# Two transformer decoder layers: layer-1 values as one f32 product per chunk, keys of both head groups in one block

### Which function is being tuned?

```python
# 16 heads of 8; encoder context enc: 16 x 1500 x 96, mask enc_mask: 16 x 1500
x = x + self_attention(layernorm(x), causal, tgt_mask) @ proj_w + proj_b
h = layernorm(x)
q = (h @ q_w + q_b)            # 56 x 128
k = (enc @ k_w + k_b)          # 1500 x 128
v = (enc @ v_w + v_b)          # 1500 x 128
attn = softmax(where(enc_mask, -inf, q k^T / sqrt(8)))     # per head
x = x + (attn v) @ out_w + out_b
h = layernorm(x)
x = x + gelu(h @ mlp1_w + mlp1_b) @ mlp2_w + mlp2_b
```

### What does the change do?

Values: GpSimd adds `c_hi` and `c_lo` back to an f32 context `c_f` during layer 0's cross attention, `c_lo` having a zero row for the constant 1 (two ScalarE copies near the start), and each value chunk is one f32 product. Keys: one block holds all 128 features, so there are 6 blocks of three passes; ScalarE writes the high parts of both groups as two 64-row copies and, for the last four blocks, an f32 copy of all 128 rows; the low parts are subtracted by VectorE for blocks 0 and 1 and by GpSimd for blocks 2 to 5, as two 64-row halves each. The fillers have a new order on every engine, the penalties of the self attention move ahead of the third layer norm's transpose, and at the start the column constants are loaded ahead of the identity.

```diff
-KEY_BANKS = (3, 6, 4, 4, 5, 5, 4, 5, 2, 6, 3, 5)
-KEY_BUFS = 4
-VALUE_BANKS = (7, 3, 1, 4, 3, 5)
+KEY_BANKS = (5, 3, 4, 5, 3, 5)
+BY_DVE = 2
+VALUE_BANKS = (3, 7, 3, 4, 4, 2)
+CONTEXT_AT = ((0,), (1, 2, 3), (4, 5), ())
...
-        k_f = [ctxa[i // 2][:, :, :].rearrange("p n c -> p (n c)")[0:SLOT, i % 2 * BLK:(i % 2 + 1) * BLK]
-               for i in range(KEY_BUFS)]
+        k_f = [ctxa[i // 2][:, :, :].rearrange("p n c -> p (n c)")[:, i % 2 * BLK:(i % 2 + 1) * BLK]
+               for i in range(B * NB - BY_DVE)]
...
+            c_f = [middle.enter_context(nc.sbuf_tensor(f"c_f{b}", [ONE + 1, T], F32)) for b in range(B)]
...
+            act.dma_start(cols[:, :], a["cols"]).then_inc(sem("cols_in"), 16)
             act.dma_start(ident[:, :], a["ident"]).then_inc(sem("ident_in"), 16)
-            act.dma_start(cols[:, :], a["cols"]).then_inc(sem("cols_in"), 16)
...
-                        pe.wait_ge(*upto("keys.lo", NB * (u + 1)))
                         pe.wait_ge(*upto("ca1.qk", u + 1))
                     if u + 1 < UNITS:
                         pe.wait_ge(*upto(n + ".qhi", queries_before(layer, u + 1)))
+                if layer == 1 and u < B and c % PB == 0:
+                    keys_ready_pe(pe, u * NB + c // PB)
...
+                if g % NC == BY_POOL[-1]:
+                    for i in CONTEXT_AT[g // NC]:
+                        context_f_pool(pool, i)
...
         def first_maxima1_pe(pe):
-            pe.wait_ge(*upto("keys.f", 9))
+            pe.wait_ge(*upto("vals.done", B * NB))
             context_queries1_pe(pe, 0, 0)
-            values_chunk_pe(pe, 3, (2, 3))
+            keep_clock_pe(pe, 0, PAIR_CLOCK)
             pe.wait_ge(*upto("ca1.qhi", 1))
-            pe.wait_ge(*upto("vals.done", 3))
             for k in range(MAXIMA // 2):
                 if k == 1:
                     pe.wait_ge(*upto("ca1.qs", 2))
-                    pe.wait_ge(*upto("keys.f", 10))
                 first_maxima_pe(pe, 1, k)
                 if k == 0:
-                    keys_pe(pe, 11)
-                elif k == 1:
-                    pe.wait_ge(*upto("keys.f", 11))
-                    values_chunk_pe(pe, 4, (0, 1))
+                    pe.wait_ge(*upto("keys.lo", 2 * BY_DVE))
+                    keys_pe(pe, 4)
                 elif k == 2:
-                    pe.wait_ge(*upto("keys.f", 12))
+                    pe.wait_ge(*upto("keys.f", 2))
                     context_queries1_pe(pe, 0, 1)
-                    values_chunk_pe(pe, 4, (2,))
                 elif k == 3:
                     context_queries1_pe(pe, 1, 0)
-                    values_chunk_pe(pe, 4, (3,))
-                    pe.wait_ge(*upto("vals.done", 4))
                     context_queries1_pe(pe, 1, 1)
                 elif k == 4:
                     first_scores_pe(pe, 1, 0)
                     pe.wait_ge(*upto("ca1.qlo", 1))
-                    values_chunk_pe(pe, 5, (0,))
-                else:
-                    values_chunk_pe(pe, 5, (1,))
+                    keys_pe(pe, 5)
+                elif k == 5:
                     for c in range(1, AHEAD):
                         first_scores_pe(pe, 1, c)
-            values_chunk_pe(pe, 5, (2, 3))
             shift_pe(pe, 1, 0)
             keep_clock_pe(pe, 7, PAIR_CLOCK)
...
         def key_block(i):
-            u, k = i // NB, i % NB
-            return u, u // B, u % B, slice(k * BLK, (k + 1) * BLK)
+            b, k = i // NB, i % NB
+            return b, slice(k * BLK, (k + 1) * BLK)
+
+        def key_rows(i, e):
+
+            b, at = key_block(i)
+            return k_hl[half(e), e * B + b, at], k_hl[half(1 - e), e * B + b, at]
 
         def keys_pe(pe, i):
-            u, e, b, at = key_block(i)
+            b, at = key_block(i)
             if i == 0:
                 pe.wait_ge(*upto("keys.w_hi", 2))
                 pe.wait_ge(*upto("keys.w_lo", 1))
             dst = ps[:, KEY_BANKS[i], 0:BLK]
-            pe.matmul(dst, k_wr[0:C, 0, e, :], c_lo[b][:, at], start=True, stop=False)
-            pe.matmul(dst, k_wr[:, 1, e, :], c_hi[b][0:QKB + 1, at], start=False, stop=False)
-            pe.matmul(dst, k_wr[:, 0, e, :], c_hi[b][0:QKB + 1, at], start=False, stop=True
+            pe.matmul(dst, k_wr[0:C, 0, :], c_lo[b][0:C, at], start=True, stop=False)
+            pe.matmul(dst, k_wr[:, 1, :], c_hi[b][0:QKB + 1, at], start=False, stop=False)
+            pe.matmul(dst, k_wr[:, 0, :], c_hi[b][0:QKB + 1, at], start=False, stop=True
                       ).then_inc(sem("keys.T"), 1)
 
         def keys_act(act, i):
-            u, e, b, at = key_block(i)
             act.wait_ge(*upto("keys.T", i + 1))
-            act.copy(k_hl[:, u, at], ps[:, KEY_BANKS[i], 0:BLK]).then_inc(sem("keys.hi"), 1)
-            if i >= KEY_BUFS:
-                act.wait_ge(*upto("keys.lo", i - KEY_BUFS + 1))
-            act.copy(k_f[i % KEY_BUFS], ps[0:SLOT, KEY_BANKS[i], 0:BLK]).then_inc(sem("keys.f"), 1)
+            for e in range(2):
+                act.copy(key_rows(i, e)[0], ps[half(e), KEY_BANKS[i], 0:BLK]).then_inc(sem("keys.hi"), 1)
+            if i >= BY_DVE:
+                act.copy(k_f[i - BY_DVE], ps[:, KEY_BANKS[i], 0:BLK]).then_inc(sem("keys.f"), 1)
+
+        def keys_dve(dve, i, e):
+            high, low_ = key_rows(i, e)
+            dve.wait_ge(*upto("keys.hi", 2 * i + e + 1))
+            dve.tensor_tensor(low_, ps[half(e), KEY_BANKS[i], 0:BLK], high.bitcast(F32), ALU.subtract
+                              ).then_inc(sem("keys.lo"), 1)
 
         def keys_pool(pool, i):
-            u, e, b, at = key_block(i)
-            pool.wait_ge(*upto("keys.hi", i + 1))
-            pool.wait_ge(*upto("keys.f", i + 1))
-            pool.tensor_tensor(k_hl[0:SLOT, u, at], k_f[i % KEY_BUFS], k_hl[0:SLOT, u, at].bitcast(F32), ALU.subtract
-                               ).then_inc(sem("keys.lo"), 1)
-
+            pool.wait_ge(*upto("keys.f", i - BY_DVE + 1))
+            for e in range(2):
+                high, low_ = key_rows(i, e)
+                if i == BY_DVE and e == 0:
+                    pool.wait_ge(*upto("ca1.qm", UNITS))
+                else:
+                    pool.wait_ge(*upto("keys.lo_pool", 2 * (i - BY_DVE) + e))
+                pool.tensor_tensor(low_, k_f[i - BY_DVE][half(e), :], high.bitcast(F32), ALU.subtract
+                                   ).then_inc(sem("keys.lo_pool"), 1)
+
+        def keys_ready_pe(pe, i):
+            if i < BY_DVE:
+                pe.wait_ge(*upto("keys.lo", 2 * (i + 1)))
+            else:
+                pe.wait_ge(*upto("keys.lo_pool", 2 * (i - BY_DVE + 1)))
+
+
+        def context_f_pool(pool, i):
+            b, k = i // NB, i % NB
+            at = slice(k * BLK, (k + 1) * BLK)
+            pool.wait_ge(*upto("sa0.o", 2))
+            pool.wait_ge(*upto("c_lo", B * NB))
+            pool.wait_ge(*upto("c_lo_row", B))
+            pool.tensor_tensor(c_f[b][:, at], c_hi[b][0:ONE + 1, at].bitcast(F32), c_lo[b][:, at].bitcast(F32), ALU.add
+                               ).then_inc(sem("c_f"), 1)
 
         def values_chunk_pe(pe, i, chunks):
 
             b, k = i // NB, i % NB
+            if i == 0 and chunks[0] == 0:
+                pe.wait_ge(*upto("c_f", B * NB))
             for j in chunks:
                 keys = slice((PB * k + j) * KP, (PB * k + j + 1) * KP)
-                dst = ps[0:KP, VALUE_BANKS[i], j * D:(j + 1) * D]
-                pe.matmul(dst, c_hi[b][0:ONE + 1, keys].bitcast(F32), v_w[:, :], start=True, stop=False)
-                mm = pe.matmul(dst, c_lo[b][:, keys].bitcast(F32), v_w[0:C, :], start=False, stop=True)
+                mm = pe.matmul(ps[0:KP, VALUE_BANKS[i], j * D:(j + 1) * D], c_f[b][:, keys], v_w[:, :],
+                               start=True, stop=True)
...
             pe.wait_ge(*upto("pen_s", 1))
-            pe.wait_ge(*upto("x_copied", 3))
-            pe.wait_ge(*upto("vals.done", 1))
+            pe.wait_ge(*upto("ff0.u", FB))
+            pe.wait_ge(*upto("vals.done", 2))
...
-                    pe.wait_ge(*upto("keys.f", 5))
-                    keys_pe(pe, 5)
+                    keys_pe(pe, 1)
...
-            for i in range(3):
-                keys_pool(pool, i)
             ln_pool(pool, "ln3")
             biased_pool(pool, "sa1", 3, 3)
-            for i in (3, 4):
-                keys_pool(pool, i)
-            for i in range(5, 8):
-                keys_pool(pool, i)
             ln_pool(pool, "ln4")
             biased_pool(pool, "ca1", 4, 4)
             masked_query1_pool(pool, 0)
             low_query1_pool(pool, 0)
             masked_query1_pool(pool, 1)
-            keys_pool(pool, 8)
             low_query1_pool(pool, 1)
             for u in range(B, UNITS):
                 masked_query1_pool(pool, u)
-            for i in range(9, UNITS * NB):
+            for i in range(BY_DVE, B * NB):
                 keys_pool(pool, i)
+            pool.wait_ge(*upto("keys.lo_pool", 2 * (B * NB - BY_DVE)))
             for u in range(B, UNITS):
```

(143 more changed lines are left out.)

2 lines of the change are left out of this document (1 added, 1 removed).

### What did one profiled run look like?

One profiled execution on the slowest core, in us unless ns is written; L12 is line 12 of the kernel. 1 busy time (PEld: TensorE's weight loads), 2 busy tenths in 40 slices (PEclk: granted clock), 3 DMA queues, 4 the chain that ended last, 5 costly groups with the idle time before them and its releaser, 6 DMA issues.

```text
span 215.6 us, 3864 instructions; the slowest of 8 cores (213.9 to 215.6 us)
## 1 busy us (share of the span) xinstructions
PE 199.5 (93%) x1506; PEld 160.3 (74%) x1506; DVE 117.0 (54%) x216; ACT 134.3 (62%) x260; POOL 74.9 (35%) x83
## 2 busy tenths in 40 slices
PE   0498979899999999999999999999999999999995
PEld 0485967678788788888877975898766667677694
DVE  4038676788676566732232458439675774750031
ACT  6236366497788776687966864767556645546522
POOL 7601066984224423322550862549900000000010
PEclk9999999999999999999999999999999999999999
DMA  4999770000000000000000000000000000000000
GB/s 103 291 306 320 175 282 3 2 5 2 0 3 0 0 0 3 0 0 0 0 5 0 0 0 3 0 0 5 0 0 3 0 3 0 5 0 3 0 3 12
DMA packets 3458, 8.28 MB, mean 38 GB/s; under 512 B 784, under 2 KB 1408, under 8 KB 3440
## 3 DMA queue, kind: packets, MB, share of 16 engines
q1 hardware_dynamic: 3152, 7.95, 11.9%
q10 hardware_dynamic: 288, 0.08, 0.2%
HBM read 7.97 MB, written 0.07 MB: 37 GB/s over the span
## 4 chain that ended last, share of the span: by engine, by line
PE 81%; DVE 11%; DMA 3%; ACT 2%; issue 1%; POOL 0%; ACTq 0%; DVEq 0%; POOLq 0%
PE ps L614 8%; PE ps L518 7%; PE ps L672 5%; PE ps L607 5%; PE ps L604 4%; PE ps L652 4%; PE ps L654 4%; PE ps L605 4%; PE ps L653 4%; DVE pmax L545 3%; DMA cols<-in_cols 3%; PE ps L346 3%; DVE pmax L538 3%; PE ps L1101 2%; PE ps L1100 2%; PE ps L290 2%
## 5 line engine op out<-in xcount | busy, mean ns | idle before, releaser
L624 ACT ACTIVATE pT<-ps 125x448 f32<-125x448 f32 x80 | 42.9, 546 | 26.8 <-PE ps L614 25.1
L545 DVE TENSOR_REDUCE pmax<-ps 112x1 f32<-112x500 f32 (+1 forms) x66 | 43.2, 677 | 21.5 <-PE ps L518 21.5
L632 POOL TENSOR_TENSOR p_lo<-pT,p_hi 125x448 fp32r<-125x448 f32 x20 | 23.8, 1188 | 41.2 <-ACT p_hi L628 41.2
L628 ACT CAST p_hi<-pT 125x448 fp32r<-125x448 f32 x48 | 27.3, 569 | 1.4
L317 POOL TENSOR_TENSOR rstd<-var,neg_half 128x1 f32<-128x1 f32 x6 | 3.3, 557 | 70.6 <-DVE var L299 70.6
L518 PE MATMUL ps<-c_hi,q_hi 99*112 99x500 f32 (+1 forms) x66 | 26.2, 402 | 0.9
L632 DVE TENSOR_TENSOR p_lo<-pT,p_hi 125x448 fp32r<-125x448 f32 x28 | 18.2, 650 | 12.3 <-ACT p_hi L628 11.9
L607 PE MATMUL ps<-qk_hi,k_hl 128*125 128x448 f32 x48 | 19.0, 400 | 0.0
L614 PE MATMUL ps<-q_lo,c_hi 99*125 99x448 f32 x48 | 17.9, 373 | 0.4 <-ACT q_lo L593 0.4
L604 PE MATMUL ps<-q_lo,c_hi 96*125 96x448 f32 x48 | 18.2, 380 | 0.0
L652 PE MATMUL ps<-p_hi,cv_hi 125*97 125x448 f32 x48 | 17.7, 369 | 0.1
(11 more groups left out here) (195 smaller groups left out, 408.9 us busy)
## 6 DMA issues: line engine op xcount, KB each, us to landing
ctxa<-in_ctx SPq DMA_DIRECT2D x2, 594.0 KB, 11.1
full<-in_full SPq DMA_DIRECT2D x1, 631.0 KB, 13.8
sa_wq<-in_sa_wq SPq DMA_DIRECT2D x1, 512.0 KB, 6.7
sa_wk<-in_sa_wk SPq DMA_DIRECT2D x1, 512.0 KB, 7.8
sa_wv<-in_sa_wv SPq DMA_DIRECT2D x1, 512.0 KB, 8.7
sa_wo<-in_sa_wo SPq DMA_DIRECT2D x1, 512.0 KB, 10.0
ca_wq<-in_ca_wq SPq DMA_DIRECT2D x1, 512.0 KB, 13.4
ca_wo<-in_ca_wo SPq DMA_DIRECT2D x1, 512.0 KB, 18.3
```

The source lines that it names most:

```text
L545: dve.tensor_reduce(pmax[0:w, u % B, t, i % NB:i % NB + 1], ps[0:w, g % 2, 0:BLK], AX.X, ALU.max).then_inc(sem(n + ".free"), 1)
L624: act.activation(pT[g % (DEPTH, PAIR_DEPTH)[layer]][:, :], ps[0:KP, 2 + g % 3, 0:HS], ACT.Exp, scale=scale).then_inc(sem(n + ".p"), 1)
L628: act.copy(p_hi[g % DEPTH][:, :], pT[g % DEPTH][:, :]).then_inc(sem("ca0.ph"), 1)
L632: eng.tensor_tensor(p_lo[g % DEPTH][:, :], pT[g % DEPTH][:, :], p_hi[g % DEPTH][:, :].bitcast(F32), ALU.subtract).then_inc(sem("ca0" + sig ...
```

### What were the times without the change?

| What | Value |
|---|---|
| Median of 3 runs | 218.05 us (217.66 to 218.29) |
| The profiled execution's own time | 217.4 us |
| Its span (slowest core) | 215.6 us; the eight cores 213.9 to 215.6 us |
| Busy: PE, PEld | 199.5 us (93%), 160.3 us (74%) |
| Busy: DVE, ACT, POOL | 117.0 us (54%), 134.3 us (62%), 74.9 us (35%) |
| Granted TensorE clock | 1.0 on all cores (0.999 on one) |
| Chain that ended last | PE 81%, DVE 11%, DMA 3%, ACT 2% |
| POOL key low halves, L1090, 64x500 | 12, 1251 ns mean |
| DVE maxima, L538, 2x500 columns | 12, 1196 ns mean |
| DVE subtraction `p_lo`, L632, 125x448 | 28, 650 ns mean |

### What happened to the run time?

The kernel now needs 2.9% more time.

The changed kernel took 224.18 us in the median (223.67 to 225.13, 4 runs) against 217.86 us for the kernel before (217.65 to 218.29): 6.3 us more, ratio 1.029 (95% interval 1.025 to 1.034). The profiled execution took 223.75 us, with spans of 220.0 to 221.9 us. In a few executions of these kernels, the kernel before among them, the cores of one die show a lower clock throughout and the time is 240 us or more; all medians here leave those out.

The account below looks back on a forecast made before the run. It took chains through VectorE, ScalarE and GpSimd as the bound, TensorE's work in their shadow. 218.05 - 1.5 (earlier cross attention) + 1.5 (GpSimd wait) + 0.4 (identity) less 0.3 made up gave 218.2 us, range 216.6 to 219.3.

Parts of the forecast that it names:

- the sum: Whole kernel: 218.05 - 1.5 + 1.5 + 0.4 less 0.3 gives 218.2 us, no change.
- GpSimd's wait: Cross attention: unit 2's low half comes at 160.4 or later, its reader could start at 159.0; eats the 1.5 us.
- The eight half blocks: GpSimd between the first two units' queries and the last two's low halves: 9.8 us, where four took 4.9.
- the slow case: GpSimd's half blocks, each waiting for the one before, take 1.35 us: near 219.2 us; chance of slower 0.32.
- The row taken as price: GpSimd's key half blocks ahead of the last low halves: priced at 1.22 us each.
- 0.8 us ahead of 143.61: GpSimd's queries: their start comes only some 0.8 us earlier than 143.61.
- 1.5 us back ahead of the cross attention: Up to the cross attention: 2 us back before the first maxima, some 0.6 us wait after; begins 1.5 us earlier.
- The 1 us up to the fourth layer norm: Ahead of the fourth layer norm, held back by two key subtractions on VectorE: 1 us comes back.
- The 1 us behind that norm: Between the fourth layer norm and the first maxima: 1 us comes back.
- The wait between the maxima for the queries that GpSimd makes: First maxima: they keep their length, 1.2 us each, then wait some 0.6 us for GpSimd's queries.
- 0.4 us for the identity landing late: Start: column constants load first; if the identity lands as late, its transpose of 0.44 us moves behind: plus 0.4 us.
- the 0.3 us said to be made up there: Cross attention: it makes up 0.3 us, taken off the sum.

Follow-up runs that it names:

- the first gaps filled and GpSimd's order mended: Changed kernel with idle matmuls in TensorE's gaps from 136 to 144 us and GpSimd's low halves of units 2 and 3 ahead of key blocks 3 to 5: 221.10 us.
- the first gaps filled and GpSimd's order as the change had it: Changed kernel with idle matmuls in TensorE's gaps from 136 to 144 us alone, GpSimd's order untouched: 222.25 us, ratio 1.022.

### Why was the prediction wrong?

The main cause of the 6.3 us is that the change thinned TensorE's work in one stretch and piled up GpSimd's in the next. TensorE fell to 1.2 GHz for 10 to 14 us on every core, and it waited for GpSimd in the cross attention. With idle matmuls (products of zeros that nobody reads) put into all its gaps, the one for GpSimd included, every core kept 2.4 GHz and the kernel took 221.43 us, 3.9 over the kernel before on its chip. With GpSimd's low halves for unit 2 laid ahead of three key blocks instead, and the gaps as they were, it took 221.36, 4.1 over. With both it took 219.19, 1.4 over. So the half clock cost 2.4 us (6.3 less 3.9) to 2.7 (4.1 less 1.4), the wait 2.2 (6.3 less 4.1) to 2.5 (3.9 less 1.4), and the rest of the change 1.4. The intervals leave each share open by up to 1 us, but the stages of the traces bear them out: the half clock lengthened the two stages from the fourth norm to the end of the first maxima by 2.1 us (7.24 and 9.00 against 6.53 and 7.64), the wait the one behind them by 2.5 (58.18 against 55.64).

Point by point:

- **The clock was in no term of the sum.** This is the step that failed most: it was put at nothing and cost 2.4 to 2.7 us. The prediction took fillers for work that hides in waits and costs nothing when it is gone. In this kernel they also held the clock. On the slowest core TensorE was busy 1.91 of the 4 us from 140 us on, though no single gap was over 1.2 us, and 0.50 was granted from 143.3 us. The clock row of the page before, nines throughout beside a TensorE that was busy all the time, was the hint that was passed over. The Trainium skill, in the page "TensorE: Matmul & The Clock Gate", section "What's actually happening", has the low clock as the default state, which activity releases. The runs agree: idle matmuls, which compute nothing, kept it at 1.00 on all cores.
- **GpSimd's wait was foreseen, and too short.** The prediction had the low half of unit 2 coming at 160.4 us and TensorE able to read it at 159.0, and set this wait of about 1.5 us against 1.5 us won ahead of it. Measured, TensorE came at 162.1 and waited 2.26 us on the slowest core, and 2.45 on one at full clock throughout; as nothing had been won, the wait was a loss in full. Two parts were mis-sized. The eight half blocks took 10.72 us and not 9.8, 1.34 us each and not 1.22, since each now waits for the one before: that was the slow case's 1.35. The row taken as price showed blocks with nothing between them. And GpSimd began its queries at 144.93 us, not 0.8 us ahead of 143.61, and then stood 1.26 us idle for ScalarE's high part of the second unit (0.68 at full clock). The last key blocks ahead of the low halves are what hurts: with the low halves moved ahead of them, and nothing else, the kernel took 221.36 us instead of 224.18 and TensorE no longer waited there on any core.
- **"1.5 us back ahead of the cross attention" did not come.** At full clock, and from norm 2 on, the stages up to the end of the first maxima sum to 35.56 us (6.03, 15.36, 6.53, 7.64) against 34.36 before (6.22, 14.41, 6.38, 7.35): 1.2 us lost. The 1 us up to the fourth layer norm was 0.8 us lost (0.2 gained, 0.95 lost). VectorE's four key subtractions, 1.38 us a pair, lie on the chain between the norms, the last pair right ahead of the fourth norm, which starts as it ends; moving that pair gave 0.84 us back in that stage. The 1 us behind that norm did not come either; 0.15 us were lost between it and the first maxima. TensorE's fillers had held up little: leaving the values' second products, 5.3 us of them, out of the kernel before and changing nothing else shortened the two stages to 14.20 and 6.16 us, by 0.2 us each. The wait between the maxima for the queries that GpSimd makes came as foreseen, 0.57 us on VectorE ahead of the last two.
- **The start was foreseen in direction.** The prediction gave 0.4 us for the identity landing late. Norm 1 begins at 25.8 us in the middle of 24 cores with the identity first (26.98 the latest) and at 26.6 us in the middle of 64 cores with the constants first (28.2 the latest), 0.8 us later. The slowest core of the changed kernel's profile has it at 26.44 us, that of the kernel before at 26.88, which shows how little one core's start tells. By the total of the run that put the loads back (218.69 against 219.19 us with all gaps filled and the order mended, on different chips, with ratios to the kernel before of 1.0056 and 1.0065) the 0.8 us are not settled.
- **The rest of the cross attention stayed.** Apart from the wait the stage took 55.64 us against 55.78. Of the 0.3 us said to be made up there, 0.14 came.

A rival that the runs threw out: that any filler work taken away lowers the clock. The kernel before without the values' second product kept full clock on all cores and took 216.95 us, ratio 0.997. TensorE of its slowest core was idle 0.8 and 0.9 us in two stretches of 4 us from 140 to 152 us; that of the changed kernel was idle 2.1 us from 140 to 144 us, where it fell. How much idle time it takes stays open.

### What carries over to other kernels?

Before filler matmuls are made fewer, look at the clock row and ask what it will be in the stretch that they leave: put idle matmuls where they were, in all of the gaps, since with some of them left one core or another still fell. Work that GpSimd does ahead of need is to be laid in its order behind what TensorE reads next; three key blocks that nobody needed yet cost 2.2 to 2.5 us. And a chain through a small engine is priced by the distance from start to start, waits included, not by an instruction's own time.

### What did the runs show of the hardware that was not expected?

- The fall of the clock is no fixed function of the program. With the first gaps filled and GpSimd's order mended, the gaps between the first maxima were the same on all cores. Core 5 was busy 2.69 and 2.65 of 4 us in two windows there and kept 1.00; core 3, whose work lies 1.2 us later, was busy 3.05 of the 4 us from 144 us and fell in the next window, to 0.50 by 152 us. From one execution of that kernel to the next the number of cores that fell went from two to seven. With the first gaps filled and GpSimd's order as the change had it, two cores waited 2.26 us for GpSimd and kept 1.00, where cores of the changed kernel fell after the same wait of 2.26 us. Such a kernel's time is that of the unluckiest core of eight.
- Once it has fallen, it stays down longer than the gaps that led to it: near 143 us, after gaps of 1.2 us at most, 0.50 held in the changed kernel for 3.4 us in the shortest case and 13.7 in the longest (core 0, where TensorE was busy 11.6 of the 12 us from 144 us on).
- GpSimd's 64x500 subtraction has a span of 1.25 us with or without a wait on the one before it, but the mean distance from start to start was 1.36 us with it and 1.22 without. The Trainium skill, in "Perfetto Trace Analysis", section "GPSIMD Engine Instruction", advises to go by the spacing of starts; the trace agrees: the starts show 0.14 us more for each instruction, the spans nothing.
